# ScalarE multiplies 14 of the 36 blocks of each gathered unit in the attention and preparation stages

### What does this kernel compute?

```python
x1 = gelu(layernorm(depthwise_conv3x3(x)))
offset = x1 @ off_w + off_b
mask = softmax((x1 @ mask_w + mask_b).reshape(N, H, W, G, P), -1)     # G = 16 groups, P = 9 points
...
samp = (v00 * (1 - wx) + v01 * wx) * (1 - wy) + (v10 * (1 - wx) + v11 * wx) * wy
return jnp.einsum('hwpc,hwp->hwc', samp, m)
```

### Which lines change?

ScalarE takes over the first 14 blocks of each unit in both stages, with one instruction for each block, and VectorE multiplies the other 22. In the attention `scale` stands ahead of ScalarE's first q copy and at the end of each step. In the preparation it stands after the eight xp copies, ahead of the third x1 copy, after the squares, after the GELUs and at the end. `blocks=14` makes VectorE's sum of each unit wait for `scaled`.

```diff
-            pairs, steps = HEADS // 2, HEADS // 2 * PT
+            pairs, steps, early = HEADS // 2, HEADS // 2 * PT, 6
...
-                self.background(block, self.share["attention"], ticks=PT + 2 * steps)
+                self.background(block, self.share["attention"], ticks=PT + 2 * steps, blocks=14)
...
                         nc.scalar.activation(vT[:, m, :], PS[:, m, :], ACT.Copy).then_inc(v_out, 1)
                         self.tick(act)
+                    self.scale(act, early, steps + early)
                     for r in range(2):
                         q_copy(0, r)
...
                             q_copy(*quarter_at(j))
+                        if j < steps:
+                            self.scale(act, early + j + 1, steps + early)
...
-                    early = 6
...
-            self.background(block, self.share["prepare"], first=store)
+            self.background(block, self.share["prepare"], first=store, blocks=14)
...
                     nc.scalar.activation(xp[m % 4][:], PS[:, m % 4, :], ACT.Copy).then_inc(xp_ready, 1)
                 for t in range(CT):
+                    if t % 2 == 0:
+                        self.scale(act, 5 * (t // 2 + 1), 26)
                     act.wait_ge(dw_sum, t + 1)
...
                     nc.scalar.activation(sq[t % 2], x1[:, t, :], ACT.Square).then_inc(sq_ready, 1)
+                self.scale(act, 13, 26)
                 act.wait_ge(var_done, CT)
...
                                          bias=self.col("ln_b", t)).then_inc(gelu_out, 1)
+                self.scale(act, 23, 26)
                 act.wait_ge(e_in, 1)
                 e = tmp[:, 0:PT * NMSK]
                 nc.scalar.activation(e, e, ACT.Exp).then_inc(e_out, 1)
+                self.scale(act, 1, 1)
```

### What does the profiler show before the change?

One profiled execution on the slowest core, in us unless ns is written; L12 is line 12 of the kernel. 1 busy time (PEld: TensorE's weight loads), 2 busy tenths in 40 slices (PEclk: granted clock), 3 DMA queues, 4 the chain that ended last, 5 costly groups with the idle time before them and its releaser, 6 DMA issues. The chain is left out here.

```text
span 17232.0 us, 108798 instructions
## 1 busy us (share of the span) xinstructions
PE 8968.8 (52%) x32544; PEld 4344.1 (25%) x32544; DVE 9777.5 (57%) x9864; ACT 4819.9 (28%) x13141; POOL 9173.4 (53%) x9221
## 2 busy tenths in 40 slices
PE   5754564355624563455425563456354574655557
PEld 3322232122312231222212231223122231222223
DVE  6646755575547745585557654775536854433333
ACT  2324421242214321442224220442114421211111
POOL 0015665666566655666566656566545655555540
PEclk8876777577766776677757776678676786877779
DMA  1021112111121113111211113111311113111110
GB/s 58 8 55 42 44 49 65 57 45 52 52 70 43 53 40 80 42 45 49 65 58 44 51 43 79 42 46 49 75 55 53 45 45 85 60 62 61 62 56 33
DMA packets 890494, 913.63 MB, mean 53 GB/s; under 512 B 692417, under 2 KB 702657, under 8 KB 880642
## 3 DMA queue, kind: packets, MB, share of 16 engines
q0 software_dynamic: 294912, 604.57, 12.5%
q1 hardware_dynamic: 594946, 301.65, 6.1%
HBM read 770.26 MB, written 135.28 MB: 53 GB/s over the span
## 5 line engine op out<-in xcount | busy, mean ns | idle before, releaser
L131 POOL DMA_INDIRECT gat<-corner_tables,idx x9216 | 9173.0, 995 | 7525.1 <-DVE dcn L168 2966.2
L795 PE MATMUL PS<-hc,ident 128*128 128x512 f32 (+2 forms) x4096 | 2007.9, 651 | 559.1 <-DVE hc L839 358.5
L168 DVE TENSOR_REDUCE dcn<-gat 128x32 f32<-128x1152 f32 x1024 | 2160.7, 2110 | 145.2 <-ACT gat L148 86.6
L148 ACT ACTIVATE gat<-gat,wts 128x32 f32<-128x32 f32 x8384 | 1884.7, 307 | 444.7 <-issue 443.2
L162 DVE TENSOR_TENSOR gat<-gat,wts 128x1152 f32<-128x1152 f32 (+3 forms) x1024 | 1106.9, 1081 | 829.2 <-DMA gat<-corner_tables,idx 692.4
L862 DVE TENSOR_TENSOR_SCAN hs<-dA,PS 128x1024 f32<-128x1024 f32 x672 | 1531.6, 2279 | 38.9 <-issue 6.0
L795 PEld LDWEIGHTS PS<-hc,ident 128*128 128x128 f32 x4096 | 1033.9, 285 | 1197.6 <-issue 653.4
L1071 PE MATMUL PS<-ident,E 128*128 128x128 f32 x4096 | 685.8, 313 | 992.2 <-ACT ET L1140 433.6
L1216 DVE COPY ET<-PS 128x512 f32<-128x512 f32 x512 | 348.9, 681 | 1240.5 <-remote 910.7
L1688 PE MATMUL PS<-M,wp 128*32 128x512 f32 x5120 | 692.4, 689 | 401.2 <-DVE wp L1743 166.5
L1071 PEld LDWEIGHTS PS<-ident,E 128*128 128x128 f32 x4096 | 530.4, 161 | 1298.2 <-issue 1146.0
(11 more groups left out here) (243 smaller groups left out, 11806.3 us busy)
## 6 DMA issues: line engine op xcount, KB each, us to landing
gat<-corner_tables,idx POOLq DMA_INDIRECT x9216
corner_tables<-xp SPq DMA_DIRECT2D x1024, 64.0 KB, 2.2
D<-in_dist_dram SPq DMA_DIRECT2D x8, 4096.0 KB, 12.2
wqkv<-in_qkv_w_dram SPq DMA_DIRECT2D x8, 3072.0 KB, 10.3
corner_tables<-gat SPq DMA_DIRECT2D x1, 17280.0 KB, 54.8
X<-in_x_dram SPq DMA_DIRECT2D x32, 512.0 KB, 5.3
w_in<-in_in_w_dram SPq DMA_DIRECT2D x16, 1024.0 KB, 5.0
w_c<-in_c_w_dram SPq DMA_DIRECT2D x16, 1024.0 KB
```

The source lines that it names most:

```text
L131: nc.gpsimd.indirect_dma_start(bd.gat[n % self.NG][:, k * 4 * CG:(k + 1) * 4 * CG], None, bd.rows, bass.IndirectOffsetOnAxis(ap=bd.idx[:, ...
L148: ins = nc.scalar.activation(block, block, ACT.Copy, scale=weights[:, i:i + 1])
L168: nc.vector.tensor_reduce(bd.dcn[m % 2][:, g * CG:(g + 1) * CG], gat[:].rearrange("p (k c) -> p c k", c=CG), AX.X, ALU.add).then_inc(self. ...
L795: mm = nc.tensor.matmul(PS[:, p.ybank(d, h), 0:p.hl], self.ident[:], src[:, j, h * p.hl:(h + 1) * p.hl], start=(c == 0 and j == 0), stop=( ...
```

### What were the times without the change?

| | |
|---|---|
| median of 3 executions | 17190.76 us (17188.34 to 17268.06) |
| profiled execution | 17233.61 us, span 17232.0 us |
| busy PE / DVE / ACT / POOL | 8968.8 / 9777.5 / 4819.9 / 9173.4 us |
| mean granted clock | 0.727 of full speed |

### What was predicted before the run?

No engine fills either stage, so order within it decides. Attention 50 us plus preparation 35 us, 85 us for five images and about 65 us for the last two, give 555 us more: 17740 us, range 17330 to 18080.

### Did it help?

The kernel now needs 2.0% more time.

The changed kernel took 17569.74 us (median of 8, 17533.77 to 17604.82) against 17229.92 us (median of 8) for the kernel before: a ratio of 1.0195, 95% interval 1.0177 to 1.0214, some 340 us more. The profiled execution spans 17473.1 us, about 100 us less than the median, so the sizes of stages are taken from its trace and the size of the whole from the times.

The account below looks back on a forecast made before the run.

Parts of the forecast that it names:

- The attention, 50 us each: Attention: 4.3 us of ScalarE at each step's end delays VectorE's sum; about 100 us over 32 steps, part hidden, 50 counted.
- The preparation, 35 us each: Preparation: VectorE work moved behind the xp copies, units before the logarithm and late buffers for GpSimd; 35 us counted.
- Taps and sums of VectorE that move behind the xp copies: Preparation: VectorE halts at its first sum; about half its first two tiles' taps and three sums move, some 20 us.
- GpSimd without buffers: Preparation: GpSimd gets buffers back later, a cost without a size of its own.
- Scaling ahead of the logarithm: Preparation: three units of ScalarE scaling stand before the logarithm that VectorE's normalization needs, 13 us.
- The later units: Preparation: scaling of the later units is hidden by ScalarE's 46 us wait before the last exponential.
- VectorE's gain: VectorE's multiply: 22 blocks cost 0.87 us against about 1.35 us for 36, half a microsecond less a unit.
- The other side of the forecast: Long attention waits swallow ScalarE's work, VectorE gains about 170 us over 350 units: 17020 us; faster by over 0.5%: 0.09.

### Why was the prediction right on the direction, and where a term of it failed?

The kernel became slower, as forecast: ratio 1.0195 (1.0177 to 1.0214), 17570 us beside a forecast of 17740 us with a range of 17330 to 18080 us. The sum behind it was 555 us, 50 us for each attention and 35 us for each preparation of the five images that it took to have the full quotas (six have them, which would make it 575 us); measured were about 340 us.

**Main cause.** The loss is made in the preparation of the deformable convolution. With ScalarE's share in that stage alone the kernel was 1.85% slower (1.57 to 2.12%), with the share in the attention alone 0.27% (0.15 to 0.38%). In the changed kernel's trace the seven preparations grew by 287 us, in two places. From the last xp copy (ScalarE's copies of the projected input, which DMA then stores into the gather table) to the logarithm of the layer norm it is 282 us more, because VectorE's first sum waits 53 us for ScalarE, which scales only behind its eight xp copies; the copies themselves became 125 us shorter meanwhile. In the om products and additions (PE's products with the offset and mask weights, and VectorE's addition of their bias) it is 198 us more, of which the tail behind them gives 68 us back.

Three runs divide the loss. Scaling the first three units between the xp copies, in place of behind them, took away 0.42 points (44 us in the preparations of the traces; the intervals of the two runs overlap). Taking VectorE's waits for ScalarE away as well, with ScalarE's instructions and its own waits for the gathers kept, left 0.54%, 0.89 points less (149 us in the preparations), though this run was made on another chip, where the kernel before is 1% slower. The larger part of what those two kernels lose is one thing in the trace: idle time of VectorE ahead of the eight om additions, beside GpSimd's gathers. That part of it which no engine and no transfer ends sums to 16 us over the kernel before, 245 us in the changed kernel, 312 us with the hand-over in early order and 107 us without hand-over. With eight of nine gathers of that stage left out there was none (46 us idle, all ended by PE).

**The attention, 50 us each: this term failed.** The prediction took a step to grow by 3 us, about 100 us in 32 steps, and let half of it fall into the long waits. Two sizes were off.
- The cost where no long wait hides it is half as large. With eight of nine gathers left out of the attention, ScalarE's share made the 32 steps 39 us longer (277 to 316 us, 1.2 us a step) and the entry, the time ahead of the first exponential, 12 us, 51 us in all. One reason is ScalarE's 14 instructions: they take 3.07 us together, where the prediction multiplied the 0.306 us of a single one to 4.3 us; back to back, one starts 0.212 us after the other. By the Trainium skill, "ScalarE: Activation LUTs", section "What ACT_TABLE_LOAD costs", ScalarE's ACTIVATE instructions back to back overlap by about 93 ns. The trace agrees (306 - 212 = 94 ns).
- The long waits swallow nearly all of it, not half. With all gathers an attention grew by 3 us (this stage changed alone) to 7 us (both changed) on average. The steps grew from about 430 to 450 us, and the entry shrank from 80 to 62 us.

**The preparation, 35 us each: the sum was nearly right, 41 us measured, but by luck, as its parts were not.**
- Taps and sums of VectorE that move behind the xp copies, 20 us forecast: 33 us measured, the fall of the stretch from the last copy to the logarithm when the stop was taken away.
- GpSimd without buffers was counted as a cost only. But its stop of 58 us began with the first xp copy, and beside no gathers the copies, paced by their table stores, took 52 us in place of 75 us in the first five images, 9 us less in the sixth and the same in the last: a gain of 18 us on average. With eight of nine gathers left out they took 52 us too.
- Scaling ahead of the logarithm, 13 us forecast: 7 to 9 us measured, again because 14 instructions take 3.07 us.
- The later units were said to be hidden in ScalarE's 46 us wait before the last exponential. They are not: the om products and additions ahead of it became 28 us longer on average, and only 10 us came back in the tail behind them. The prediction had no term for this, and it outweighs the copies' gain.

**VectorE's gain** was sized rightly: 22 blocks take 0.883 us (forecast 0.87 us) in place of 1.35 us.

**The other side of the forecast**, that the long waits swallow ScalarE's work and VectorE's half microsecond a unit is gained, has its first half shown in the attention and its second half refuted: with that stage changed alone the kernel is 0.27% slower, not faster.

What stays open: why the long waits ahead of the om additions come in all seven preparations with the hand-over and in three of seven without it, with equally many scaling instructions (of the five images that run in one loop, with the same code, the first two have them and the next three not), and what inside the chip holds the engines up while gathers run. The kernel before has as dense gathers beside its om additions and no such waits, so the gathers were needed for them but not enough.

### What carries over to other kernels?

Before moving work to an idle engine, find out what ends its idle time and who will wait for the moved piece: here ScalarE was idle 72% of the time, but VectorE's sum stood behind it and idle time of VectorE rose by more than its work fell. Long waits that no engine ends swallowed the new work as long as they stood (attention, 51 us of cost, 3 to 7 us seen), so a change there was nearly free and nearly worthless here; test them first by thinning the background transfers that run beside them. Placing a handed-over piece ahead of the wait that paces the helper engine saved 33 us an image here, but expect that a stopped gather stream lets other transfers run faster: with the stop gone the copies took 21 us more again.

### What did the runs show of the hardware?

While GpSimd issues indirect gathers one after another (0.95 us and 0.30 us of pause each), the other engines can come nearly to a stand. In an attention of the kernel before, PE, VectorE and POOL around one such wait:

```profile
8203.70 1.10 PE L1085 MATMUL PS<-ET,vT 128*64 128x256 f32 x3 [0.83 <-issue]
8205.83 0.40 PE L1085 MATMUL PS<-ET,vT 128*64 128x256 f32 x1 [1.03 <-issue]
...
8222.22 0.69 DVE L1216 COPY ET<-PS 128x512 f32<-128x512 f32 x1 [20.40 <-remote]
```

```profile
8217.54 0.94 POOL L131 DMA_INDIRECT gat<-corner_tables,idx  x1 [0.30 <-issue]
8226.60 0.94 POOL L131 DMA_INDIRECT gat<-corner_tables,idx  x1 [8.12 <-DVE dcn L168]
```

PE drops to one or a few matmuls every 1 to 2 us, ScalarE and VectorE wait 19 and 20 us, and 3.7 us after the last gather of the burst has ended, they go on. Of 73 waits of 6 us or more ahead of this copy in the seven attentions, 953 us in all, 65 end within 5 us of the begin of such a pause, where chance alone would give one in six. ScalarE shows the same in the changed kernel's preparation, 1.40 us from one scaling instruction to the next in place of 0.22 us:

```profile
8614.43 0.32 ACT L148 ACTIVATE gat<-gat,wts 128x32 f32<-128x32 f32 x1 [1.08 <-issue]
8615.99 0.32 ACT L148 ACTIVATE gat<-gat,wts 128x32 f32<-128x32 f32 x1 [1.24 <-issue]
8617.39 0.32 ACT L148 ACTIVATE gat<-gat,wts 128x32 f32<-128x32 f32 x1 [1.08 <-issue]
```

Late code is a candidate for the cause. Of the 73 waits, 54 have a packet of the queue q8 ("instruction") within the 12 us ahead of them or inside them, in the attention shown 10 of 12; but such packets come every 38 us or so in the steps, so that chance alone would give about six in ten, and each takes only 0.9 to 1.6 us. In the changed kernel it is 19 of 44 such waits, no more than chance, which speaks against late code there. The other instruction queue, q14, grew from 367 to 408 packets (3.01 to 3.34 MB) with the 5276 added instructions. The Trainium skill, "Runtime: NRT & Kernel Launch", section "Instruction fetch mechanics", says that engines refill their code in blocks of 16 KiB through a DMA queue while they run, and that this is mostly hidden. The block size agrees with q8 (4.41 MB in 269 packets), while q14's packets have 8.2 KB; that it is hidden was not tested apart from the gathers. Only the gathers were shown to be needed for the waits.
